# Writing out a loop over pairs of batches in a fused attention and gated feed-forward kernel

**Profiler page.** How to read it: one execution, slowest core, us unless ns; L and a number is a source line. 1 busy time by engine, 2 the same in 40 slices (tenths; PEclk the granted TensorE clock), 3 DMA queues, 4 the chain that set the end, 5 groups by cost and what they waited for, 6 DMA issues and landing times.

```text
span 2097.3 us, 34795 instructions
## 1 busy us (share of the span) xinstructions
PE 1887.3 (90%) x10136; PEld 1204.1 (57%) x10136; DVE 1767.0 (84%) x2801; ACT 1257.0 (60%) x2218; POOL 1536.4 (73%) x1222
## 2 busy tenths in 40 slices
PE   6889999998999999999999999998999999999976
PEld 4446655556655556655556665555665555665545
DVE  7788888888888988888888888888888888888945
ACT  2666656557656656656656656656656656656642
POOL 1687787787787787787787777787777787787783
PEclk9899999999999999999999999999999999999998
DMA  2000000000000000000000000000000000000000
GB/s 75 21 21 31 21 31 31 20 20 30 20 30 30 20 20 30 20 30 30 20 20 30 20 30 30 20 20 30 20 30 30 20 20 30 20 30 20 10 21 21
DMA packets 19378, 53.63 MB, mean 26 GB/s; under 512 B 5136, under 2 KB 6800, under 8 KB 19344
## 3 DMA queue, kind: packets, MB, share of 16 engines
q1 hardware_dynamic: 19344, 53.19, 7.2%
HBM read 36.41 MB, written 16.78 MB: 25 GB/s over the span
## 4 chain that ended last, share of the span: by engine, by line
PE 43%; DVE 37%; issue 13%; ACT 3%; POOL 3%; DVEq 1%; SPq 0%; POOLq 0%; DMA 0%; ACTq 0%
DVE row_max L899 13%; DVE x L956 10%; PE ps_s L480 8%; PE ps_st L588 7%; PE ps_s L588 7%; PE ps_o L512 6%; DVE g_stack L892 4%; PE ps_st L494 3%; DVE stats L941 3%; PE ps_o L542 3%; DVE x L935 2%; PE ps_m L460 2%; PE ps_o L608 2%; POOL rstd L365 2%; PE ps_m L468 1%
## 5 line engine op out<-in xcount | busy, mean ns | idle before, releaser
L732 ACT ACTIVATE probs<-ps_st 128x512 f32<-128x512 f32 x1024 | 572.0, 606 | 308.8 <-PE ps_st L494 306.2
L899 DVE TENSOR_REDUCE row_max<-ps_s 128x1 f32<-128x512 f32 x1024 | 659.6, 685 | 65.9 <-PE ps_s L480 59.3
L350 POOL TENSOR_TENSOR tile_sum<-tile_sum,probs 128x512 f32<-128x512 f32 x512 | 655.8, 1281 | 46.7 <-POOL tile_sum L346 0.5
L480 PE MATMUL ps_s<-k_stack,g_stack 128*128 128x512 f32 x1024 | 447.5, 459 | 67.2 <-DVE row_max L899 59.8
L356 POOL TENSOR_TENSOR hid_lo<-hid,hid_hi 128x512 fp32r<-128x512 f32 x192 | 265.8, 1385 | 265.3 <-ACT hid_hi L760 265.3
L494 PE MATMUL ps_st<-g_stack,k_stack 128*128 128x512 f32 x1024 | 437.5, 449 | 14.2 <-ACT probs L732 8.6
L956 DVE TENSOR_SCALAR x<-x,mean_var,rstd 128x256 f32<-128x256 f32 x256 | 318.6, 1295 | 55.3 <-POOL rstd L365 54.4
L480 PEld LDWEIGHTS ps_s<-k_stack,g_stack 128*128 128x128 f32 x1024 | 198.5, 197 | 271.8 <-DVE row_max L899 236.3
L346 POOL TENSOR_TENSOR tile_sum<-probs 128x512 f32<-128x512 f32 x256 | 331.7, 1296 | 13.6 <-ACT probs L732 13.6
L494 PEld LDWEIGHTS ps_st<-g_stack,k_stack 128*128 128x128 f32 x1024 | 194.5, 193 | 202.8 <-ACT probs L732 154.7
L512 PE MATMUL ps_o<-probs,x_b 128*32 128x512 f32 x2048 | 273.0, 606 | 3.5 <-DVE x L982 1.8
(11 more groups left out here) (101 smaller groups left out, 2236.7 us busy)
## 6 DMA issues: line engine op xcount, KB each, us to landing
x_a<-in_L_attn_x SPq DMA_DIRECT2D x32, 512.0 KB, 3.2
x_b<-in_L_attn_x SPq DMA_DIRECT2D x32, 512.0 KB, 3.2
out_x<-x SPq DMA_DIRECT2D x32, 512.0 KB, 2.6
raw_gate<-in_L_ffn_w_gate SPq DMA_DIRECT2D x1, 768.0 KB, 6.7
raw_up<-in_L_ffn_w_up SPq DMA_DIRECT2D x1, 768.0 KB, 8.5
raw_down<-in_L_ffn_w_down SPq DMA_DIRECT2D x1, 768.0 KB, 9.8
vk<-in_L_attn_Vk SPq DMA_DIRECT2D x4, 32.0 KB, 2.0
bv_rows<-in_L_attn_bv SPq DMA_DIRECT2D x1, 128.0 KB, 5.0
```

The costliest lines, as they stand in the source:

```text
L350: last = nc.gpsimd.tensor_tensor(total, total, probs[:, h, k, :], ALU.add)
L480: mm(ps_s[:, i % 2, :], g_stack[:, h, q * P:(q + 1) * P], k_stack[:, h, :], start=True, stop=True).then_inc(s_ready, 1)
L732: nc.scalar.activation(probs[:, h, k, :], ps_st[:, i % 2, :], ACT.Exp).then_inc(exp_done, 1)
L899: v.tensor_reduce(row_max[:, q, h:h + 1], ps_s[:, i % 2, :], AX.X, ALU.max).then_inc(max_done, 1)
```

**Timings so far.**

| what | value |
|---|---|
| median of three runs | 2099.93 us |
| span of the profiled execution | 2097.3 us |
| instructions in the span | 34795 |
| TensorE (PE) busy | 1887.3 us (90%), 10136 matmuls |
| VectorE (DVE) busy | 1767.0 us (84%) |
| GpSimd (POOL) busy | 1536.4 us (73%) |
| ScalarE (ACT) busy | 1257.0 us (60%) |
| chain that ended last | PE 43%, DVE 37%, issue 13%, ACT 3%, POOL 3% |

**Reference program.**

```python
q = _lowrank(xh, Uq, Vq, bq); k = _lowrank(xh, Uk, Vk, bk); v = _lowrank(xh, Uv, Vv, bv)
attn = softmax(einsum('bqhd,bkhd->bhqk', q, k) / DH ** 0.5)
x = _layernorm(x + einsum('bhqk,bkhd->bqhd', attn, v).reshape(b_, s_, D))
h = silu(x @ wg.T) * (x @ wu.T)          # wg, wu, wd: int32 weights / 127
x = _layernorm(x + h @ wd.T)
```

**Change tried.** On each of the five engines the loop over pairs is replaced by a Python loop that writes every step out, so `step` is called with plain batch numbers, and every count of a wait is a constant. Work, order, buffers and semaphores stay as they are.

```diff
 # SyncE
             for s in range(PEEL):
                 step(s)
-            with sp.Fori(PEEL // 2, NB // 2 - 1) as pair:
-                for s in range(2):
-                    step(s, pair)
-            for s in range(NB - 2, NB + 3):
+            for s in range(PEEL, NB + 3):
                 step(s)
...
 # GpSimd
-            with pool.Fori(PEEL // 2, NB // 2 - 1) as pair:
-                for s in range(2):
-                    step(*batches(s, pair), Batch(s + 1, pair))
-            for s in range(NB - 2, NB + 3):
+            for s in range(PEEL, NB + 3):
                 step(*batches(s), Batch(s + 1) if s + 1 < NB else None)
...
 # TensorE
                 for s in range(2, PEEL):
                     step(*batches(s), general)
-                with pe.Fori(PEEL // 2, NB // 2) as pair:
-                    for s in range(2):
-                        step(*batches(s, pair), general)
-                for s in range(NB, NB + 3):
+                for s in range(PEEL, NB + 3):
                     step(*batches(s), general)
...
 # ScalarE, and VectorE alike
-            with act.Fori(PEEL // 2, NB // 2) as pair:
-                for s in range(2):
-                    step(*batches(s, pair))
-            for s in range(NB, NB + 3):
+            for s in range(PEEL, NB + 3):
                 step(*batches(s))
```

**Effect.** Change in run time: +0.93%.

The changed kernel takes 2119.26 us (median of 4 runs, 2119.12 to 2120.65) against 2100.38 us beside it: ratio 1.0093, 95% interval 1.0079 to 1.0108, slower by about 19 us.

A forecast was written before the change was run, and what follows sets the result against it. It took a chain alternating between TensorE (busy 90%) and VectorE (84%) to bound the kernel, untouched by the change; removing about 28 x 0.03 us, under 1 us, was its only summed gain. Forecast 2098 us, between 2080 and 2120.

The forecast's parts named there:

- no change: Whole kernel's time within 0.2% of before: chance 0.44, against 0.30 for faster and 0.26 for slower.
- fetching: Fetches of straight code fall behind and stall TensorE once a step: 1.33 us, 28 steps, 37 us, so 2137 us.
- The registers are computed under running work, nothing on the path to remove: Register arithmetic behind the waits, on every engine: removing it gains about 28 x 0.03 us, under 1 us.
- The comparison of straight and looped steps: Kernel before: straight window 64.33 us, looped mean 63.00 us; without TensorE's busy time 5.07 against 5.04 us, so no difference.
- granted clock: TensorE's clock, 0.95 in the straight window and 0.97, 1.00, 0.98 after it, was said to explain the windows' different lengths.
- VectorE's norms: Four norm instructions take 5.49 us straight and 5.37 us looped, each following a wait for GpSimd after 1.42 and 1.41 us.

**Why the prediction was wrong.**

The prediction was 2098 us, with no change as the likeliest case; the kernel takes 2119.26 us, clearly slower. That lies 0.7 us inside the upper end of the stated range of 2080 to 2120 us. The one way to the slower side that was named, fetching, was not at work, so that the range held is luck.

- **Main cause.** GpSimd adds up probability tiles, and most of its additions need the one just before. With GpSimd's loop alone written out the kernel takes 2118.81 us against 2099.09 us, the whole loss, and with all engines written out but the two waits ahead of these dependent additions in the other order it takes 2092.28 us. The constants let the wait for GpSimd's own addition before, which always ends last, move out of the addition into a wait instruction of its own. The gap in front of a dependent addition grows from 79 ns in the loop to 144 ns, on 16 additions in each of 26 steps: 27 us of idle time on GpSimd, for 19 us of the kernel. The Trainium skill says in "Perfetto Trace Analysis", section "Identifying Dependency Chains", that instructions which wait on several engines may get EventSemaphore instructions in front of them with the additional conditions; the trace agrees, with 512 of them ahead of 512 additions.
- **The registers are computed under running work, nothing on the path to remove.** This was what I had worked out, and it was true as far as it went: with the four other engines written out and GpSimd in its loop the kernel takes 2096.22 us, 2.9 us or 0.14% less, although "issue" fell from 13% to 3% of the chain that ended last. But I counted only what the change removes. The step that failed is that it adds nothing to an engine's own chain: where a wait stands was taken to be indifferent, and it cost 65 ns on 416 additions. The sum itself gave under 1 us of gain; the other 1 us of the 2098 had no term. GpSimd's loop has 13 passes and 26 steps, where I counted 14 and 28 for every engine.
- **The comparison of straight and looped steps.** It was the right one to make, and the straight steps in the trace before did carry the cost. I explained their length with the granted clock, then subtracted TensorE's busy time and compared 5.07 us in a straight step at clock 0.95 with a mean of 5.04 us over looped steps at all clocks. Steps of equal clock say otherwise: a looped step at 0.95 took 63.96 us with 63.96 - 59.45 = 4.51 us left over, the straight one 64.27 us with 5.07 us (64.33 us as I had cut it). That is 0.31 us longer, or 8 us over the 26 steps. In the written-out kernel two steps at 0.97 are on average 0.44 us longer than two looped ones.
- **VectorE's norms.** Of the norm instructions I read 5.49 us for four straight and 5.37 us for four looped, and let the difference pass. It was the sign: four of these instructions take 1.38 us when GpSimd is idle, so beside its additions they run at GpSimd's pace, and a longer gap there is theirs too. Their mean follows the mean gap through the five traces: 1283 ns at 78 ns, 1288 and 1295 at 91, 1323 and 1329 at 144. The Trainium skill, "SBUF — State Buffer", section "SBUF: two separate sides", calls the port pair that GpSimd shares with certain VectorE operations an exclusive lock: the instruction that starts first has it for its whole length, and the other engine is blocked. The trace agrees, with a norm instruction as long as one 1.28 us addition and its gap. GpSimd, 73% busy and 3% of the chain, was left out of the argument, though it sets the pace of the norm instructions, 10% of the chain. They grew by 325.7 - 318.6 = 7.1 us in all, and TensorE's idle time over 25 steps by 8.8 us; that they are the only way by which the gap reaches TensorE is argued from these sizes and was not tried by itself.
- **Fetching**, named as the way to the slower side with 2137 us: it grew from 0.43 to 1.89 MB and cost nothing that can be seen, since the kernel with the waits in the other order fetches just as much and is the fastest, and the one with GpSimd alone written out fetches 0.53 MB and has the whole loss.
- **The clock.** Over the 25 steps it fell from 0.98 to 0.96 in both kernels with the longer gap everywhere and in none of the others, and over whole executions it was 0.958 to 0.960 in all eight of these two kernels and 0.967 to 0.971 in all 31 of the other three kernels whose clock is on record, so this is not chance. Of the 17.4 us that the 25 steps lost, 8.6 us is busy time of TensorE, which did the same matmuls at the lower clock, and 8.8 us is waiting: about half each. That the longer gap made TensorE lose the clock, rather than only shifting when the low stretches come, is argued from these five kernels and was not tried by itself.

**What to carry to other kernels.**

When waits turn from registers to constants, look at which of an instruction's waits ends up in an instruction of its own: put the wait that ends last where the instruction itself carries it, above all in a chain of dependent instructions on one engine (here, on GpSimd, by writing that wait first). Compare straight and looped steps engine by engine and at equal granted clock, before any excess is put down to the clock. An engine that is rarely on the chain still counts when a busier one keeps step with it. A mean over straight and looped code hides the two values of which it is made: the gap ahead of GpSimd's additions was 91 ns on average before, 79 in the loop and about 144 in straight steps.

**What the hardware showed that I had not expected.**

The order of two waits, one of them long fulfilled, is worth 144 - 78 = 66 ns a dependent instruction on GpSimd, and 73.7 - 40.1 = 33.6 us of such idle time were worth 2119.26 - 2092.28 = 27 us of the kernel. Four norm instructions of 128x256 take 1.38 us with GpSimd idle and 5.36 us beside its additions. And a loop of two whole steps was cheap to run again: the kernel before fetched 0.43 MB in all, for 35 steps that written out fetch 1.89 MB, and its loops on four engines together cost 2099.09 - 2096.22 = 2.9 us.
